# Dense attention: value products two key tiles behind the scores instead of one

### What does this kernel compute?

```python
qkv = x @ w_qkv + b_qkv                       # x: (8, 3137, 64)
q, k, v = ...                                 # (8, 16, 3137, 4) each
attn = jax.nn.softmax(jnp.einsum('bhqd,bhkd->bhqk', q, k), axis=-1)
out = jnp.einsum('bhqk,bhkd->bhqd', attn, v)
return out @ w_proj + b_proj
```

### What does the change do?

The value products run two tiles behind the scores (t-2) instead of one, there are six probability buffers instead of five, each two halves of 449 columns instead of 512, and the copy of the accumulator stands at tile 1 of the next block instead of tile 0. The function that gives out the units (`make_timeline`) is not edited except for one more event at its end.

```diff
+T_PROBS = 6
@@ make_timeline
-    events += [("weigh", SEGMENTS, 0, 0), ("sums", SEGMENTS * BLOCKS - 1)]
+    events += [("weigh", SEGMENTS, 0, 0), ("weigh", SEGMENTS, 0, 1), ("sums", SEGMENTS * BLOCKS - 1)]
@@ buffers
-        pb = [sb(f"probs{n}", [P, 2, QW]) for n in range(PROBS)]
+        pb = [sb(f"probs{n}", [P, 2, WIDE]) for n in range(T_PROBS)]
@@ VectorE, weigh
                     nb = s * BLOCKS + qb - 1
-                    if t == 0 and nb >= 0:
+                    if t == 1 and nb >= 0:
                         width = WIDTHS[nb % BLOCKS]
                         dve.wait_ge(weighed, START + TILES * (nb + 1))
                         vec.tensor_copy(acc_sb[:, 0:width], acc[:, 0:width]).then_inc(acc_copied, 1)
@@ TensorE, weigh
-                    k = (s * BLOCKS + qb) * TILES + t - 1
+                    k = (s * BLOCKS + qb) * TILES + t - 2
...
-                        probs = pb[(2 * k + h // 2) % PROBS]
+                        probs = pb[(2 * k + h // 2) % T_PROBS]
@@ ScalarE, scores
-                        if n >= PROBS:
-                            act.wait_ge(weighed, START + (n - PROBS) // 2 + 1)
-                        sc.activation(pb[n % PROBS][0:keys_of(t), :, 0:width], ring[0:keys_of(t), n % RING, :, 0:width], ACT.Exp).then_inc(exp_done, 1)
+                        if n >= T_PROBS:
+                            act.wait_ge(weighed, START + (n - T_PROBS) // 2 + 1)
+                        sc.activation(pb[n % T_PROBS][0:keys_of(t), :, 0:width], ring[0:keys_of(t), n % RING, :, 0:width], ACT.Exp).then_inc(exp_done, 1)
```

### Where does the old version spend its time?

How to read it: one execution, slowest core, us unless ns; L and a number is a source line. 1 busy time by engine, 2 the same in 40 slices (tenths; PEclk the granted TensorE clock), 3 DMA queues, 4 the chain that set the end, 5 groups by cost and what they waited for, 6 DMA issues and landing times. The chain is left out here.

```text
span 14075.8 us, 275963 instructions
## 1 busy us (share of the span) xinstructions
PE 12332.1 (88%) x107090; PEld 3976.9 (28%) x107090; DVE 6405.0 (46%) x15436; ACT 11351.5 (81%) x14143; POOL 1511.3 (11%) x1561
## 2 busy tenths in 40 slices
PE   4579999999998999999999989998877698997999
PEld 2322222222222322222222222222111233333333
DVE  5664544445454544545454444431100544442665
ACT  0069999999999999999999999999998466665333
POOL 1110000000000000001000000000000000000554
PEclk7689999999999999999999999999999798897999
DMA  0000000000000000000000000000000000001232
GB/s 18 10 12 9 7 11 11 8 13 8 9 7 11 11 7 10 10 7 8 13 9 9 6 11 11 8 9 6 4 1 4 10 18 13 18 13 35 59 75 56
DMA packets 551536, 201.72 MB, mean 14 GB/s; under 512 B 515931, under 2 KB 525382, under 8 KB 550214
## 3 DMA queue, kind: packets, MB, share of 16 engines
q1 hardware_dynamic: 550214, 183.48, 6.2%
HBM read 123.79 MB, written 59.85 MB: 13 GB/s over the span
## 5 line engine op out<-in xcount | busy, mean ns | idle before, releaser
L1287 ACT ACTIVATE probs<-ring 128x898 f32<-128x898 f32 (+1 forms) x11200 | 9309.5, 941 | 489.8 <-PE ring L1238 440.4
L1222 PE MATMUL acc<-probs,v 128*5 128x449 f32 x44800 | 5360.5, 546 | 723.6 <-ACT probs L1287 576.4
L1238 PE MATMUL ring<-qt,kt 32*128 32x449 bf16 (+1 forms) x22400 | 2276.8, 363 | 164.8 <-ACT probs L1287 158.3
L1238 PEld LDWEIGHTS ring<-qt,kt 32*128 32x128 bf16 (+1 forms) x22400 | 645.2, 91 | 4566.8 <-ACT probs L1287 3818.7
L1917 ACT ACTIVATE ca_probs<-ca_ring 128x1024 f32<-128x1024 f32 (+4 forms) x1744 | 1267.7, 781 | 599.9 <-PE ca_ring L1862 412.7
L1222 PEld LDWEIGHTS acc<-probs,v 128*5 128x5 f32 x44800 | 727.5, 85 | 2148.7 <-issue 2081.4
L2327 ACT ACTIVATE moe_gate<-moe_ps_a 128x512 f32<-128x512 f32 (+1 forms) x672 | 368.5, 551 | 657.2 <-PE moe_ps_b L2288 653.9
L634 POOL TENSOR_TENSOR arena<-arena,hm 128x392 f32<-128x392 f32 x512 | 440.3, 890 | 3455.3 <-DVE arena L731 3455.3
L1862 PE MATMUL ca_ring<-ca_qkt 128*128 128x512 bf16 (+4 forms) x3488 | 770.7, 337 | 16.0 <-ACT ca_probs L1917 14.4
L1884 PE MATMUL ca_acc<-ca_probs,ca_v 128*17 128x512 f32 (+4 forms) x6976 | 745.2, 503 | 30.8 <-issue 30.2
L2287 PE MATMUL moe_ps_a<-moe_f,moe_w_all 64*64 64x512 f32 (+3 forms) x1792 | 657.5, 582 | 40.0 <-DVE moe_hid L2224 19.0
(11 more groups left out here) (341 smaller groups left out, 11951.0 us busy)
## 6 DMA issues: line engine op xcount, KB each, us to landing
moe_spread<-shares SPq DMA_DIRECT2D x48, 1024.0 KB
ca_x<-seq SPq DMA_DIRECT2D x16, 800.0 KB, 5.7
w_x<-tokens SPq DMA_DIRECT2D x512, 12.2 KB
tokens<-arena SPq DMA_DIRECT2D x512, 12.2 KB
w_x<-padded SPq DMA_DIRECT2D x512, 12.2 KB
padded<-arena SPq DMA_DIRECT2D x512, 12.2 KB
x<-seq SPq DMA_DIRECT2D x8, 800.0 KB, 6.3
moe_x<-x SPq DMA_DIRECT2D x8, 800.0 KB, 9.6
```

Source lines behind the costliest of these rows:

```text
L1222: ins = mm.matmul(acc[32 * h:32 * h + D + 1, 0:WIDTHS[qb]], v[b % 2][0:keys_of(t), t, 4 * hg + h, :], probs[0:keys_of(t), h % 2, 0:WIDTHS[ ...
L1238: ins = mm.matmul(ring[0:keys_of(t), n % RING, h % 2, 0:WIDTHS[qb]], kt[s % 2][rows, t * P:t * P + keys_of(t)], qt[s % 2][rows, qb * WIDE: ...
L1287: sc.activation(pb[n % PROBS][0:keys_of(t), :, 0:width], ring[0:keys_of(t), n % RING, :, 0:width], ACT.Exp).then_inc(exp_done, 1)
```

### How long did it take before?

| | before |
|---|---|
| median of 3 runs | 14069.25 us (14062.4 to 14074.49) |
| the profiled execution's own time | 14077.95 us |
| its span | 14075.8 us |
| ScalarE (ACT) busy | 11351.5 us, 81% |
| TensorE (PE) busy | 12332.1 us, 88% |
| VectorE (DVE) busy | 6405.0 us, 46% |

### Faster or slower?

Run time stayed within half a per cent, down by 0.3%.

| | before | after |
|---|---|---|
| median | 14069.25 us (9 runs) | 14032.16 us (9 runs, 14017.15 to 14038.95) |
| ratio | | 0.997, 95% interval 0.9961 to 0.9978 |
| ScalarE (ACT) busy | 11351.5 us, 81% | 11323.6 us, 81% |
| TensorE (PE) busy | 12332.1 us, 88% | 12669.8 us, 90% |
| VectorE (DVE) busy | 6405.0 us, 46% | 6401.8 us, 46% |

The changed kernel is 37 us faster, 0.26%. The profiled execution took 14033.59 us, with a span of 14031.6 us.

The account below looks back on a forecast made before the run. The prediction took ScalarE's exponentials to bound the dense attention. From 14069 us it took off 65 us for earlier scores and added 10 us for the copy: about 14015 us, 8 times in 10 between 13920 and 14080.

Parts of the forecast that it names:

- The gain: Dense attention: scores after a tile without a unit start about 0.19 us earlier; 45 to 95 us over 9600 us.
- the step that it counts only where two units follow each other: Tiles without a unit: earlier scores help only before two side units, perhaps a quarter to half of 531 waits.
- a wrong floor: Busy stretch of dense attention: an exponential every 0.865 us (5.18 us for six), a key tile every 1.73 us.
- The ceiling: ScalarE's exponentials: the 489.8 us of idle time before them is the most the change can give back.
- The loss: Copy of the sums at tile 1, behind a side unit's VectorE work: 10 us more allowed for TensorE's wait.
- slow alternative: At 224 block ends VectorE copies late, TensorE stands 0.6 us: about 135 us more, 14140 us; slower given 0.10.
- No gain where front work is over: Where no front work is left: ScalarE is already nearly gapless, so nothing comes from there.

### Why was the prediction right, and where its terms were off?

**The main cause.** A large gain and a loss of two thirds of it partly cancel. The value products no longer wait for exponentials that ScalarE is still computing: putting that wait back alone into the changed kernel cost 136 us (14032.2 to 14168.6 us). In the variant whose free tile (the one tile of a block without a unit of side work) was moved to the copy's new tile it cost 146 us (13935.8 to 14082.1 us). Against it, the copy of the accumulator moved from a tile without side work to one with it: moving the free tile along with the copy gave 96 us back (14032.2 to 13935.8 us). So the change as made gains 37 us, and with the free tile moved too it gained 136 us. The six narrower buffers, alone, changed nothing (14071.25 against 14071.55 us).

**Total and direction: right.** The forecast was faster, 14015 us between 13920 and 14080; the time was 14032 us. But the forecast added it up from a gain of 65 us and a loss of 10 us, and both terms were far too small: the gain measured 136 to 146 us, the loss 86 to 96 us. That the total came within 17 us is luck, since the two errors nearly cancelled.

**The gain, a term mis-sized.** The forecast was that, with the wait gone, TensorE starts the scores of a tile with a unit earlier, by 0.19 us. That much is seen: in one such tile the unit and the scores behind it came 0.15 us earlier and ScalarE's idle time fell from 0.30 to 0.15 us; it was 0.30 us again with the wait put back. What failed was the step that it counts only where two units follow each other, at a quarter to a half of the waits. Between the two variants with the free tile moved, with the wait and without it, the exponentials from first to last differ by 138 us. Followed tile by tile in the two traces, 58 us of it lie at tiles without a unit, 56 us at a unit behind a tile without one, and only 25 us at a unit directly behind another.

The step rested on a wrong floor. An exponential was taken to need 0.865 us, from six that took 5.18 us together. In the kernel after, where front work is over, 39 in a row take 31.56 us, and with 1.08 us for the last record that is (31.56 - 1.08) / 38 = 0.80 us from start to start. A tile then needs 1.60 us of ScalarE, not 1.73 us. A tile with a long unit (1 us) and one without take TensorE 2.07 + 1.17 = 3.24 us, and ScalarE 3.21 us: on this count TensorE has no slack left to catch up with, where the forecast saw 0.2 us. Units of any length also stand in 2877 of the 4725 tiles of the 27 segments with front work, 61%, and not in about half. That this is why the gain reached ScalarE so widely is worked out from these numbers; no run tried it apart.

**The ceiling, a wrong step.** The forecast called the 489.8 us of idle time all that could be won. With the free tile moved the kernel won 136 us, while that idle time fell by only 84.6 us, to 405.2 us; 48.7 us more came out of the busy time, 9309.5 to 9260.8 us. With front work beside them the records of two exponentials in a row overlap by about 0.93 - 0.80 = 0.13 us. An exponential that starts late by less than the overlap shows no idle time at all, and one that starts later shows that much too little.

**The loss, the worst-sized term.** The forecast saw that the copy comes to stand behind a unit's VectorE work, and allowed 10 us more. TensorE's wait for it rose from 41.2 to 113.4 us between 800 and 9400 us, and moving the free tile to the copy took the wait to 31.1 us and 96 us off the time. The allowance was taken from how seldom TensorE waited for the copy before (30 times in 5000 us). But in that kernel no unit stood in front of the copy, and at 140 of 223 block ends one stood between the copy and the products that wait for it, so that TensorE had work meanwhile: there it stood 0.07 us on average before those products, and 0.71 us where none stood. In the kernel after, 140 copies have a unit in front; TensorE stands 0.99 us at the 71 of them without a unit behind the copy, and 0.58 us at the other 69.

The forecast's slow alternative, 0.6 us at each of the 224 block ends or about 135 us, had the right mechanism, but its price came by another sum. In the changed kernel the waits were fewer and longer (107 of 1.1 us on average, from 800 to 9400 us), and their price was 96 us, below the gain. In the kernel before, the displacement alone (a unit given at the copy's tile, none at the next) took the wait to 153.9 us in 144 waits and the time up by 142 us; that this is near 135 us is chance.

**No gain where front work is over: wrong, at 16 us.** The forecast took ScalarE to be gapless there, since its idle time was small; it fell only from 12.0 to 7.7 us from 9400 to 10200 us, while TensorE's wait for the exponentials went from 128.0 to 0.9 us. But idle time hides lateness here too. From the first to the last exponential of the last four segments, which have no front work, the kernel before took 1142.3 us and the kernel after 1126.6 us. The median distance from start to start went from 0.807 to 0.798 us. With the wait put back it was 0.806 us, and the stretch took 1145.6 us.

**What stays open.** With the wait in place, a unit at the copy's tile cost 142 us when products were one tile behind, and 86 us (14168.6 against 14082.1 us) when they were two behind. The same units meet the copy in both, at all 223 block ends in the lists of events. What differs is the tile behind the copy. One tile behind, it is the free tile, so that at none of the 140 ends with a unit at the copy TensorE has another unit to do meanwhile, and it stands 1.08 us on average. Two behind, 69 of the 140 have one. The granted clock also was at half, 1.2 GHz, for 488 us between 800 and 10800 us in the first of the two, against 372 us in the other. What each of these has of the 56 us wasn't separated. Nor was the unit's VectorE work tried apart from its TensorE work at that tile.

### What carries over to other kernels?

When a consumer is moved one step further behind its producer in a software pipeline, everything tied to its last step moves too. Look at what the schedule puts in front of the copy in its new place, and at what the waiting engine has to do behind it, and move the free slot along. That a step seldom made anyone wait in its old place says nothing about its new one. And take the floor of a pipelined engine from the distance of starts in a long unbroken run, and compare busy plus idle time of the group that sets the pace, not the idle time alone.

### What did the runs show of the hardware that was not expected?

- **Instructions of ScalarE overlap, and the longer a run the more.** Here is an unbroken run in the kernel after where no front work is left, and the durations of its records (shortest, median and longest in ns, then first and last start):

```profile
9849.40 31.56 ACT L1288 ACTIVATE probs<-ring 128x898 f32<-128x898 f32 x39
```
```profile
L1288 ACT ACTIVATE probs<-ring x39: 998/1085/1237, 9849.4 to 9879.9; 128x898 f32<-128x898 f32 x37, 65x898 f32<-65x898 f32 x2
```

They start 0.80 us apart, though a record lasts 1.09 us. In the kernel before, the records of a run grow from 0.92 to 1.01 us one after the other, at the same distance of 0.80 us. From 3000 to 8000 us, where runs are short, the median record is 0.93 us in both kernels. So neither the length of a record nor the busy time alone says what an exponential costs. The Trainium skill ("ScalarE: Activation LUTs", section "What ACT_TABLE_LOAD costs") says that ACTIVATEs that follow each other directly overlap by about 93 ns. This trace agrees that they overlap, and shows more: about 130 ns from 3000 to 8000 us, and 280 ns in this run.

- **TensorE's busy time is no measure of its work.** It rose by 337.7 us (12332.1 to 12669.8 us) with the same 107090 weight loads, while the kernel became faster; with the wait put back it was 12286.3 us. It is the score products whose busy time rose, at an unchanged mean of 363 ns (before, then after):

```profile
L1238 PE MATMUL ring<-qt,kt 32*128 32x449 bf16 (+1 forms) x22400 | 2276.8, 363 | 164.8 <-ACT probs L1287 158.3
```
```profile
L1239 PE MATMUL ring<-qt,kt 32*128 32x449 bf16 (+1 forms) x22400 | 2842.6, 363 | 288.4 <-ACT probs L1288 188.3
```

The two halves of a tile's scores start over 0.3 us apart in 1401 of the 5600 tiles, and did so in 167 before: TensorE now reaches them before the second half's bank is free, and the records lie side by side less. The Trainium skill ("Perfetto Trace Analysis", section "Identifying the Most-Contended Engine") says that the share of time that matmuls occupy is a bad measure of headroom on this engine, since its instructions are pipelined. This trace agrees: the share rose from 88% to 90% while the time fell by 37 us.

- **A short stand of TensorE can cost more than itself.** At the block end near 3604 us, after the 1.71 us that TensorE stood for the copy, the granted clock fell to half, 1.2 GHz instead of 2.4 GHz. The windows of the kernel after show it (us of each engine, then the clock as PEclk):

```profile
3600.00:3604.00 4.00, 2.56 (x36) 0.95 (x32) 2.05 (x6) 4.00 (x7) 0.00 (x0) 1.00 0.00 0
3606.00:3608.00 2.00, 2.00 (x16) 0.94 (x16) 0.19 (x2) 1.24 (x2) 0.00 (x0) 0.50 0.00 0
```

The four transposes of the copy took 1.11 us there, and 0.66 us at full clock in the kernel whose free tile was moved. Over 800 to 9400 us the mean granted clock was 0.98 in both kernels. Between 800 and 10800 us the clock was at half for 352 us before, 365 us after, and 434 us in the fastest kernel, so this adds to single block ends and does not explain the result.
